# Shared experts moved out of the front steps: 14 units ahead of the routed blocks, 18 beside the merges

## The chip, the core and the metric

The kernel runs on one core of one Trainium2 chip. The metric is the device time in microseconds of one execution; lower is better. Engines are named TensorE (PE), VectorE (DVE), ScalarE (ACT), GpSimd (POOL) and SyncE (SP).

## What is computed

One decoder layer on x of 16 x 128 tokens of width 256, all in float32: latent attention, then a gated long convolution over a context, then a mixture of experts. Each part adds to x. The parts that matter here, cut from the reference:

```python
x = x + _L0_attn_ref(_layernorm(x), ...)                       # attention, 16 batches
x = x + _L0_xattn_ref(ctx_2048, ctx_2048, _layernorm(x), ...)  # convolution, 16 heads of 8 columns
x = x + _L0_ffn_ref(_layernorm(x), ...)

scores = softmax(x @ gate_w.T)
topk_w, topk_ids = top_k(scores, 6)              # 6 of 16 experts, weights made to sum to 1
out = sum over experts e of combine[:, e] * swiglu(x, w13[e], w2[e])   # I = 176
out = out + swiglu(x, sw13, sw2)                 # shared expert, width 352
```

The shared expert is split into two experts of width 176 (`NS = 2`, numbers 16 and 17), so that each has the shape of a routed one.

## The kernel before

Three stages follow one another, each engine with its own order of work written out by hand and joined by semaphores.

**Attention** (0 to about 234 us) runs over the 16 batches, stores x2 in DRAM and splits the expert weights into high and low parts. The change leaves it as it is.

**Front steps** (from 239.5 us). There are 16 tiles of 128 tokens (a tile is one head `h`: 8 positions of each of 16 batches). `all_steps` calls `step(cur, x, sh, nx)` 18 times with four tiles in flight: `cur` has its convolution (`conv` on TensorE into two banks, `mix` on VectorE, `add_slots` on TensorE), `x` gets x3 (`make_x3`, `norm_x3`), is turned (`turn_x3`), rounded (`round_x3`, `rest_x3`) and gated (`gate`, `gate_exponent`, `gate_weights`), `sh` gets its ranks (`rank`, `place_rows`), its six scatters of rows into the experts' regions in DRAM (`scatter` on GpSimd, L643) and the two shared experts (`up`, `silu`, `hidden`, `turn_h`, `round_h`, `rest_h`, `down`, `finish`), whose sum with x3 SP stores as the output (`store_out`). `nx` is loaded, normed (`q_statistics`, `norm_q`) and turned (`turn_q`), and `make_kv` forms its products. GpSimd also computes the reciprocal deviations (`rstd_of`, L631 and L633).

**Hand-over.** After the last tile's ranks `count_rows`, `make_table`, `turn_table` and `read_table` form the table of which expert each block belongs to; SP waits for all scatters and the table, then loads the first x blocks.

**Blocks.** `FULL` = 96 blocks of 128 routed rows and 16 more with each expert's last rows, `NBLK` = 112. `all_blocks` runs a pipeline: `up_block` of the current block, `turn_block_h` of the one before, `turn_block_x` of the one two ahead, `down_block` of the one two before. SP loads x blocks up to 12 ahead (`AHEAD`), each slot being reused when the scatter-add of its last block has landed. GpSimd adds each result into one of three arrays in DRAM with an indirect scatter-add (L666): out itself and two accumulators.

**Merges.** At the end GpSimd adds both accumulators into out, four parts of 512 KB each, in DRAM (`add_part`, L671), every part of the second after the same part of the first.

The front step and the block step on TensorE, in their order:

```python
conv(cur,0); conv(cur,1); rank(sh); up(sh,0); up(sh,1); conv(cur,2); turn_x3(x); turn_h(sh)
conv(cur,3); add_slots(cur,0); gate(x); down(sh); turn_q(nx); add_slots(cur,1)

up_block(cur); turn_block_h(h); turn_block_x(x); down_block(y)
```

Lines: `conv` L1419, `add_slots` L1428, `turn_x3` L1437, `rank` L1452 and L1453, the three-product helper L1245 to L1247 (gate and all up products), turned hidden rows L1464, down products L1469 to L1473, `turn_q` L1403, `turn_block_x` L1549, `make_kv` L381, hidden products L1091 to L1095, the y copy `take_y` L833.

## Time and profile before

| | us |
|---|---|
| median of 3 runs | 734.71 |
| lowest to highest | 734.47 to 735.55 |
| the profiled execution | 735.7 |
| its span | 734.0 |

| engine | busy us | share |
|---|---|---|
| TensorE matmul | 645.9 | 88% |
| VectorE | 506.7 | 69% |
| ScalarE | 375.7 | 51% |
| GpSimd | 421.1 | 57% |

The span is shorter than the profiled execution by 1.7 us. Rows give the start and the length in microseconds on the span's own clock. A time in square brackets behind a row of the timeline is the idle time of the engine ahead of it, with what ended it. Matmuls overlap, so their cost is read from start to start. [...]

### The profile page before, as it was taken

The page shows a single profiled execution, that of the slowest core. Times are in us where ns is not written, and L with a number is a line of the kernel's source. Part 1 is how long each engine was busy: PE and PEld are TensorE (multiplying, and loading weights), DVE is VectorE, ACT ScalarE, POOL GpSimd, SP SyncE. Part 2 cuts the span into 40 slices and gives each one's busy share as a digit, 9 for nine tenths or more (in the row PEclk, how much of TensorE's full clock was granted, in tenths as well). Part 3 has the DMA queues.
Part 4 walks back from the last instruction along what each step waited for, and adds up shares of the span by engine and source line. Part 5 has one row for each costly group of instructions (what it writes and reads, how often), then busy time and mean ns, then how long its engine had stood idle before and what let it go on. Part 6 is the DMA issues. An engine that isn't in the chain of part 4 may idle for free.

```text
span 734.0 us, 16128 instructions
## 1 busy us (share of the span) xinstructions
PE 645.9 (88%) x4614; PEld 591.4 (81%) x4614; DVE 506.7 (69%) x1568; ACT 375.7 (51%) x1056; POOL 421.1 (57%) x470
## 2 busy tenths in 40 slices
PE   3899999999995899999999998499999999999920
PEld 2788888888884687887888887399999999999910
DVE  3798989989885588788787885256666666666610
ACT  2677777777771033334333334156666666666610
POOL 6546455464540145656656656256887777777751
PEclk9999999999996899999999999599999999999965
DMA  3293323223221023333333322489898888888767
GB/s 111 69 300 115 98 67 86 86 81 98 74 78 54 26 89 102 103 119 101 102 118 104 114 81 93 145 151 174 142 142 145 138 135 136 139 136 137 100 103 164
DMA packets 67788, 83.57 MB, mean 114 GB/s; under 512 B 7953, under 2 KB 61841, under 8 KB 67217
## 3 DMA queue, kind: packets, MB, share of 16 engines
q0 software_dynamic: 21376, 32.31, 25.2%
q1 hardware_dynamic: 46352, 50.51, 24.5%
q8 instruction: 32, 0.52, 0.3%
q14 instruction: 28, 0.22, 0.1%
HBM read 43.53 MB, written 43.45 MB: 119 GB/s over the span
## 4 chain that ended last, share of the span: by engine, by line
PE 71%; DVE 9%; DMA 6%; POOL 5%; issue 5%; ACT 3%; SPq 0%; POOLq 0%; DVEq 0%; ACTq 0%
PE bank L1428 7%; PE bank L1245 5%; PE bank L1246 5%; PE bank L1247 5%; PE bank L1326 5%; PE bank L1464 5%; PE bank L1419 4%; PE bank L1302 4%; PE bank L1549 3%; PE bank L1340 3%; PE bank L1469 2%; DMA routed_rows<-scratch,slots 2%; PE bank L1272 2%; PE bank L1470 2%; PE bank L1471 2%
## 5 line engine op out<-in xcount | busy, mean ns | idle before, releaser
L666 POOL DMA_INDIRECT routed_sum<-scratch x74 | 114.8, 1551 | 31.2 <-ACT scratch L833 14.6
L643 POOL DMA_INDIRECT routed_rows<-scratch,slots x96 | 103.9, 1082 | 26.2 <-issue 26.2
L1093 DVE SCALAR_TENSOR_TENSOR scratch<-scratch,bank 128x176 f32<-128x176 f32 x112 | 44.7, 399 | 87.7 <-ACT scratch L816 87.7
L1245 PE MATMUL bank<-wu_hi,xT_hi 128*128 (+1 forms) x288 | 96.0, 333 | 0.6 <-DVE xT_lo L1217 0.6
L1246 PE MATMUL bank<-wu_lo,xT_hi 128*128 (+1 forms) x288 | 93.7, 325 | 0.0
L1247 PE MATMUL bank<-wu_hi,xT_lo 128*128 (+1 forms) x288 | 93.3, 324 | 0.0
L727 ACT ACTIVATE scratch<-bank,nmax 128x128 f32<-128x128 f32 x256 | 72.0, 391 | 18.1 <-DVE nmax L926 17.8
L666 POOL DMA_INDIRECT out_x<-scratch x38 | 59.0, 1553 | 34.9 <-ACT scratch L833 27.1
L1428 PEld LDWEIGHTS bank<-ident,scratch 128*128 128x128 f32 x576 | 68.1, 192 | 4.2
L816 ACT ACTIVATE scratch<-bank 128x176 f32<-128x176 f32 x112 | 35.7, 318 | 69.3 <-PE bank L1247 68.7
L1428 PE MATMUL bank<-ident,scratch 128*128 128x128 f32 x576 | 69.5, 275 | 0.0
L1326 PEld LDWEIGHTS bank<-scratch 128*128 128x128 f32 x512 | 63.7, 192 | 1.9 <-issue 1.2
L1326 PE MATMUL bank<-scratch 128*128 128x17 f32 x512 | 61.8, 253 | 1.0 <-DVE scratch L919 1.0
L1464 PE MATMUL bank<-ident,scratch 128*128 128x128 f32 x288 | 53.8, 278 | 9.8 <-DVE scratch L1092 9.6
L1419 PE MATMUL bank<-scratch 128*128 128x256 f32 (+1 forms) x192 | 61.5, 446 | 0.8 <-ACT lent_rest L779 0.7
L1245 PEld LDWEIGHTS bank<-wu_hi,xT_hi 128*128 128x128 f32 x288 | 54.8, 190 | 2.0 <-issue 1.6
L1246 PEld LDWEIGHTS bank<-wu_lo,xT_hi 128*128 128x128 f32 x288 | 54.8, 190 | 0.0
L1247 PEld LDWEIGHTS bank<-wu_hi,xT_lo 128*128 128x128 f32 x288 | 54.7, 190 | 0.0
L1469 PE MATMUL bank<-wd_hi,hT_hi 128*128 (+1 forms) x144 | 51.4, 357 | 2.4 <-DVE hT_lo L1106 2.2
L833 ACT COPY scratch<-bank 128x256 f32<-128x256 f32 x112 | 42.1, 376 | 19.3 <-PE bank L1473 18.4
L1464 PEld LDWEIGHTS bank<-ident,scratch 128*128 128x128 f32 x288 | 38.4, 142 | 16.1 <-DVE scratch L1092 13.4
L1217 DVE TENSOR_TENSOR xT_lo<-bank,xT_hi 128x256 fp32r<-128x256 f32 x112 | 46.6, 416 | 5.7 <-ACT xT_hi L825 5.7
(185 smaller groups left out, 1770.6 us busy)
## 6 DMA issues: line engine op xcount, KB each, us to landing
scratch<-routed_rows SPq DMA_DIRECT2D x112, 136.5 KB, 2.6
scratch<-in_w_up SPq DMA_DIRECT2D x16, 396.0 KB, 3.2
scratch<-in_w_dn SPq DMA_DIRECT2D x16, 288.0 KB, 3.8
routed_sum<-pad_row SPq DMA_DIRECT2D x2, 2176.0 KB, 12.2
scratch<-in_x SPq DMA_DIRECT2D x32, 128.0 KB, 2.1
out_x<-routed_sum POOLq DMA_DIRECT2D x8, 512.0 KB, 9.4
scratch<-in_ctx_t SPq DMA_DIRECT2D x16, 192.0 KB, 2.5
routed_rows<-pad_row SPq DMA_DIRECT2D x17, 136.5 KB, 3.8
```

The lines of the kernel that those rows point to most:

```text
L643: g.indirect_dma_start(xs, bass.IndirectOffsetOnAxis(ap=slots[:, t.p * 8 + k:t.p * 8 + k + 1], axis=0), rows[t.p], None).then_inc(x_scatte ...
L666: g.indirect_dma_start(targets[b % ARRAYS], bass.IndirectOffsetOnAxis(ap=ids, axis=0), y_out[b % Y_BUFS], None, compute_op=ALU.add).then_i ...
L727: ins = a.activation(probs[:, (s % 8) * P:(s % 8 + 1) * P], score_b[r][:, (s % 4) * P:(s % 4 + 1) * P], ACT.Exp, bias=nmax[:, s:s + 1])
L1217: v.tensor_tensor(xT_lo[b % 2][:, :, :], xb_b[b % 2][:, 0:D].rearrange("p (c n) -> p c n", c=DC), xT_hi[b % 2][:, :, :].bitcast(F32), ALU. ...
L1245: mm(out_ap, s_hi, m_hi, start=first, stop=False, skip_group_check=True)
L1246: mm(out_ap, s_hi, m_lo, start=False, stop=False, skip_group_check=True)
L1247: return mm(out_ap, s_lo, m_hi, start=False, stop=last, skip_group_check=True)
L1326: ins = mm(pv_b[:, o:o + DH + 1], probsT[:, q:q + P], vals[:, h, :], start=True, stop=True)
L1419: ins = mm(conv_b[u % 2][:, 0:cols], toep_in[t.p][:, (lc - mc) * P:(lc - mc + 1) * P], kv[t.p][:, o:o + cols], start=(mc == 0), stop=(mc = ...
L1428: ins = mm(sums[:, lc * P:(lc + 1) * P], z[lc][:, s * GP:(s + 1) * GP], ident[:, :], start=(s == 0), stop=(s == SLOTS - 1), skip_group_che ...
L1464: ins = nc.tensor.transpose(dst[:, j * P:(j + 1) * P], src[:, j * P:(j + 1) * P], ident[:, :])
L1469: mm(dst, hi, wd_hi[:, cols], start=begin, stop=False, skip_group_check=True)
```

## The change

- The front steps lose the shared experts, the `out_sb` sum and two of the 18 steps. The convolution has four banks in place of two. `add_slots(x, 1)` and the gate of a tile move into the next step, x3 is turned at the end of a step, the ranks come after the next tile's convolutions. `make_kv` is split into two halves at two places. The first scatter of a tile is issued one step ahead of the other five; `rows`, `slots` and the x2 loads have three buffers. Token ids are computed once for all tiles, ahead of the steps.
- SP stores x3 itself as the output (`store_x3`) and the normed tile in a DRAM scratch (`store_xn`), two stores of 128 KB a tile in place of one.
- The pipeline of blocks becomes one of 144 units: 14 shared units of the first 7 tiles (`EARLY`), the 112 routed blocks, 18 shared units of the other 9 tiles (`LATE`). A tile's two units share one x (one load from the scratch, one turn, one y bank). The routing of the last two tiles and the table lie inside the first ten unit steps.
- Results of shared tiles are added into out by accumulating DMAs of GpSimd: `join_early` ahead of the routed scatter-adds, `join_late` behind the merges, each when its part of out has both merges. The merges are cut by heads instead of by batches; out is the third target and no longer the first.

The core of the diff:

```diff
+EARLY = 7
+LATE = HS - EARLY
+XS = NBLK + HS
+UNITS = NBLK + NS * HS
-    targets = [out_rows] + accs
+    targets = accs + [out_rows]
-        conv_b = banks[5:7]
+        conv_b = [banks[5], banks[6], banks[0], banks[1]]
+        units = []
+        for t in range(EARLY):
+            units += shared_units(NS * t, t, t)
+        for b in range(NBLK):
+            units.append(Unit(NS * EARLY + b, EARLY + b, True, True, b - FULL if b >= FULL else None, None, b))
+        for t in range(EARLY, HS):
+            units += shared_units(NBLK + NS * t, NBLK + t, t)
...
             # SP
+            def load_tile(t, x):
+                sp.wait_ge(xn_stored[t.r], t.third * 16 + 16)
+                sp.dma_start(x_blk[x % AHEAD][:, 0:D], x3n_dram[t.n]).then_inc(x_blk_loaded[x % AHEAD], 16)
...
             # GpSimd
             def step(cur, x, sh, nx):
+                begun = tile(cur.n - 3)
+                if begun:
+                    scatter(begun, 1, 3)
+                if nx:
+                    rstd_q(nx)
+                if begun:
+                    scatter(begun, 3, TOP)
                 if x:
-                    rstd_of(x, x3_mv, x3_stats, x3_rstd, 1)
+                    rstd_x3(x)
                 if sh:
-                    scatter(sh, 0, 3)
...
+                    scatter(sh, 0, 1)
+            scatter(tile(HS - 3), 1, 4)
+            rstd_x3(tile(HS - 1))
+            scatter(tile(HS - 3), 4, TOP)
+            scatter(tile(HS - 2), 0, TOP)
+            scatter(tile(HS - 1), 0, TOP)
+            def join_early(t):
+                pool.wait_ge(y_taken, t.n + 1)
+                pool.wait_ge(out_stored[t.p], t.half * 16 + 16)
+                g.dma_start(out_heads[t.n], y_out[t.n % Y_BUFS], accum_op=ALU.add).then_inc(y_joined[t.n % Y_BUFS], 16)
...
+            def join_late(t):
+                pool.wait_ge(y_taken, NBLK + t.n + 1)
+                pool.wait_ge(out_summed[t.n * PARTS // HS], 16 * (ARRAYS - 1))
+                g.dma_start(out_heads[t.n], y_late[t.n - EARLY], accum_op=ALU.add).then_inc(y_late_joined, 16)
...
             # VectorE
+            def step(cur, x, sh, nx):
+                if sh: rest_x3(sh)
+                if nx: q_statistics(nx)
+                mix(cur, 0); mix(cur, 1)
+                if sh: gate_maximum(sh)
+                if cur.n == HS - 1: rest_x(units[0])
+                if nx: toep_diag(nx); make_kv(nx, 0); norm_q(nx)
+                if sh: gate_weights(sh)
+                if x: make_x3(x)
+                mix(cur, 2)
+                if sh: place_rows(sh)
+                if nx: make_kv(nx, 1)
+                if x: norm_x3(x); name_rows(x)
+                mix(cur, 3)
...
             # TensorE
+            def step(cur, x, sh, nx):
+                conv(cur, 0); conv(cur, 1)
+                if cur.n == HS - 1: turn_x(units[0])
+                if sh: gate(sh)
+                if x: add_slots(x, 1)
+                conv(cur, 2); conv(cur, 3)
+                if sh: rank(sh)
+                add_slots(cur, 0)
+                if x: turn_x3(x)
+                if nx: turn_q(nx)
+            add_slots(last, 1)
+            gate(tile(HS - 2))
+            def unit_step(s, cur, h, y, x):
+                if cur: up(cur, expert_of(cur))
+                if s == 1: rank(tile(HS - 2))
+                if s == 2: turn_x3(last)
+                if s == 3: gate(last)
+                if s == 5: rank(last)
+                if s == 6: count_rows()
+                if s == 9: turn_table()
+                if h: turn_h(h)
+                if x: turn_x(x)
+                if y: down(y, expert_of(y))
```

Short conditionals are written on one line here. In the unit steps VectorE has `place_rows` at 1 and 5, `rest_x3(last)` at 2, `gate_maximum` at 3, `gate_weights` at 4, `begin_table` at 6, `end_table` at 7 and `read_table` at 9; ScalarE has `round_x3(last)` at 2 and `gate_exponent(last)` at 3.

## Rows read from the trace of the kernel before

**Rows 1.** The page's first part: busy time, share of the span, instructions.

```profile
PE 645.9 (88%) x4614; PEld 591.4 (81%) x4614; DVE 506.7 (69%) x1568; ACT 375.7 (51%) x1056; POOL 421.1 (57%) x470
```

**Rows 2.** The page's 40 slices of 18.35 us, TensorE's busy tenths.

```profile
PE   3899999999995899999999998499999999999920
```

**Rows 3.** Windows: stretch, its length, busy us (instructions) per engine, PEclk, DMA share, GB/s.

```profile
416.00:429.30 13.30, 12.64 (x90) 11.11 (x89) 10.83 (x41) 5.07 (x10) 8.11 (x10) 1.00 0.34 110
450.00:460.00 10.00, 6.09 (x40) 5.19 (x40) 7.07 (x36) 4.54 (x9) 7.69 (x8) 1.00 0.33 111
460.00:475.00 15.00, 6.45 (x26) 4.85 (x27) 3.25 (x12) 1.33 (x3) 4.21 (x5) 0.57 0.41 125
479.08:697.35 218.27, 218.19 (x1636) 214.83 (x1635) 135.11 (x438) 135.13 (x435) 167.00 (x108) 1.00 0.85 139
730.00:734.00 4.00, 0.00 (x0) 0.00 (x0) 0.00 (x0) 0.00 (x0) 0.00 (x0) 0.50 0.00 0
```

**Rows 4.** Timeline of TensorE over one steady front step: start, length, engine, line, operation.

```profile
420.59 1.24 PE L1419 MATMUL bank<-scratch 128*128 128x256 f32 x4
...
422.03 0.41 PE L1245 MATMUL bank<-wu_hi,xT_hi 128*128 128x352 f32 x1
...
424.04 1.03 PE L1419 MATMUL bank<-scratch 128*128 128x256 f32 x4
425.16 0.44 PE L1437 MATMUL bank<-ident,scratch 128*128 128x128 f32 x2
...
426.65 1.46 PE L1419 MATMUL bank<-scratch 128*128 128x384 f32 x4
...
430.54 0.36 PE L1469 MATMUL bank<-wd_hi,hT_hi 128*128 128x256 f32 x1
...
431.80 0.38 PE L1403 MATMUL bank<-ident,lent_rest 128*128 128x128 f32 x2
...
434.03 1.24 PE L1419 MATMUL bank<-scratch 128*128 128x256 f32 x4
```

**Rows 5.** Groups by line, 320 to 426.5 us (eight steps): busy us, mean ns, idle.

```profile
L1106 DVE TENSOR_TENSOR hT_lo<-bank,hT_hi 128x512 fp32r<-128x512 f32 x8 | 5.5, 683 | 0.0
L1091 DVE TENSOR_TENSOR scratch<-scratch,bank 128x176 f32<-128x176 f32 x16 | 5.4, 336 | 0.0
```

**Rows 6.** Timeline of GpSimd over one step.

```profile
330.09 0.18 POOL L631 TENSOR_TENSOR ve<-x_mv,eps 128x1 f32<-128x1 f32 x1 [3.31 <-DVE x_mv L987]
...
332.45 0.96 POOL L643 DMA_INDIRECT routed_rows<-scratch,slots  x1 [0.30 <-issue]
...
338.34 1.61 POOL L643 DMA_INDIRECT routed_rows<-scratch,slots  x1 [0.30 <-issue]
343.83 0.18 POOL L631 TENSOR_TENSOR ve<-x_mv,eps 128x1 f32<-128x1 f32 x1 [3.88 <-DVE x_mv L987]
```

**Rows 7.** The page's DMA issues: count, KB each, median us to landing.

```profile
scratch<-in_ctx_t SPq DMA_DIRECT2D x16, 192.0 KB, 2.5
```

**Rows 8.** Timeline of VectorE: both products of make_kv.

```profile
338.30 1.55 DVE L381 TENSOR_TENSOR scratch<-scratch 128x640 f32<-128x640 f32 x2
```

**Rows 9.** The chain that ended last, at the end of the blocks: start, length, piece.

```profile
695.58 0.16 PE bank L1245
...
697.35 0.16 PE bank L1245
...
701.59 0.38 ACT scratch L833
...
703.81 3.83 DMA out_x<-scratch
```

**Rows 10.** Timeline of ScalarE at the last gate.

```profile
454.46 1.28 ACT L791 ACT_TABLE_LOAD   x1
```

**Rows 11.** The chain that ended last, at the hand-over: row starts, first x block.

```profile
468.46 1.26 SPq L403
...
469.92 2.13 DMA scratch<-routed_rows
```

More of the change, by code:

```diff
@@ L503, in _ @@
-            all_steps(step)
+                ahead = tile(cur.n + 2)
+                if ahead and ahead.n > 2:
+                    load_x2(ahead)
+                if x:
+                    store_x3(x)
+                if ahead:
+                    load_toep(ahead)
+                if x:
+                    store_xn(x)
+                if ahead:
+                    load_ctx(ahead)
+                if cur.n == HS - 2:
+                    sp.wait_ge(conv_done, 4 * (HS - 1))
+                    for n in range(4):
+                        load_tile(tile(n), n)
@@ L1232, in _, with unit_step @@
-            dve.wait_ge(table_made, 2)
-            rest_block_x(0)
-            rest_block_x(1)
-            all_blocks(block_step)
+            last = tile(HS - 1)
+            rest_x3(tile(HS - 2))
+            make_x3(last)
+            gate_maximum(tile(HS - 2))
+            gate_weights(tile(HS - 2))
+            norm_x3(last)
+            name_rows(last)
+            expert = []
+            def unit_step(s, cur, h, y, x):
+                if s == 1:
+                    place_rows(tile(HS - 2))
+                if cur:
+                    b = cur.block
+                    if b is not None and b % 8 == 0:
+                        if b == 0:
+                            dve.wait_ge(table_made, 2)
+                        expert.extend(eight(dve, experts, b, 0, E - 1) if b < FULL else range(b - FULL, b - FULL + 8))
+                    hidden(cur, None if b is None else expert[b])
+                if s == 2:
+                    rest_x3(last)
+                if s == 3:
+                    gate_maximum(last)
+                if s == 5:
+                    place_rows(last)
+                if h:
+                    rest_h(h)
+                if x:
+                    rest_x(x)
+                if s == 4:
+                    gate_weights(last)
+                if s == 6:
+                    begin_table()
+                if s == 7:
+                    end_table()
+                if s == 9:
+                    read_table()
@@ L1585, in _, with expert_of, unit_step @@
-            pe.wait_ge(table_made, 2)
-            turn_block_x(0)
-            turn_block_x(1)
-            all_blocks(block_step)
+            last = tile(HS - 1)
+            add_slots(last, 1)
+            gate(tile(HS - 2))
+            expert = []
+            def expert_of(u):
+                return u.expert if u.expert is not None else expert[u.block]
+            def unit_step(s, cur, h, y, x):
+                if cur:
+                    b = cur.block
+                    if b is not None and b < FULL and b % 8 == 0:
+                        expert.extend(eight(pe, experts, b, 0, E - 1))
+                    up(cur, expert_of(cur))
+                if s == 1:
+                    rank(tile(HS - 2))
+                if s == 2:
+                    turn_x3(last)
+                if s == 3:
+                    gate(last)
+                if s == 5:
+                    rank(last)
+                if s == 6:
+                    count_rows()
+                if s == 9:
+                    turn_table()
+                if h:
+                    turn_h(h)
+                if x:
+                    turn_x(x)
+                if y:
+                    down(y, expert_of(y))
```

589 lines of the change are left out of this document (286 added, 303 removed).

## The prediction

> **What bounds the kernel now.** I read the page's totals first: TensorE is busy 645.9 us, 88% of the span [rows 1]. The slices say where the rest is: near nine tenths everywhere, except at the hand-over from the front steps to the blocks and in the last two slices [rows 2]. So there are two holes, and the question is what each is made of. The windows answer it [rows 3]. In a steady front step TensorE, VectorE and GpSimd are busy 12.6, 10.8 and 8.1 us of 13.3. [...] In the block stage (479 to 697 us) TensorE is busy for all of 218 us, with DMA at 0.85. After that the DMA engines alone merge partial sums until 730 us, and nothing moves in the last 4 us. Front steps and blocks are both bound by TensorE; the hand-over (the last routing, the table, the first loads) and the merges are chains in which TensorE has nothing to do.
>
> The reader should see that the shared experts' TensorE work is bound to the front steps and so lies where TensorE is full anyway. Moved to both holes, it costs nothing there as far as it fits.
>
> **Step period, removed work.** One steady step on TensorE runs from 420.59 to 434.03, 13.44 us [rows 4]. Shared work in it: both up products 422.03 to 424.04 = 2.01; the turned hidden rows with the wait before them, 425.60 (end of the x3 turn) to 426.65 = 1.05; the down products 430.54 to 431.80 = 1.26. Left: 13.44 - 4.32 = 9.1 us. VectorE has 10.8 us busy per step [rows 3]; the shared part is (5.4 + 5.5)/8 for two groups, eight steps each [rows 5] and about 1.0 for the two smaller products, the sum into out_sb and the id increment, together 2.35, so 8.5 busy. Its chained one-column operations leave gaps of about 0.03 to 0.1 us each, and its first operation of a step (rest_x3) now waits for norm_x3, TensorE's turn and ScalarE's copy, some 1.3 us after norm_x3 with 0.9 us of VectorE work beside it: about 9.5 us. GpSimd still issues six scatters and two rstd pairs. From one rstd to the end of the sixth scatter is 330.09 to 339.95 = 9.86 us, plus the 0.30 idle that stands ahead of each scatter = 10.2 [rows 6]. So with the shared work gone GpSimd is next, and VectorE close behind. I take **10.2 us**. If the sixth scatter lasted like the others it would be 9.5; that is the lower end. The upper end, 11.5, is the case in which the rings of VectorE and GpSimd wait for one another as they do at 343.83, where GpSimd's rstd waited 3.88 us [rows 6].
>
> Queues moved past: SP now stores x3 and the normed tile in each step (two transfers of 128 KB) ahead of the ctx load. I put this at nothing: from norm_x3 to the next make_kv VectorE has about 3.9 us of other work, against a landing of 2.5 [rows 7] behind one store's issue. If the cover fails it costs about 0.5 us a step, inside the upper end. Scatter 0 of a tile goes one step ahead of the other five; three row buffers give the landing a whole step, so no wait is expected. SP's wait for the convolutions before it loads the first tiles has only stores of x3 behind it. The seven early joins stand ahead of the scatter-adds on GpSimd, each waiting for a y copy; they are issued during early units, while GpSimd is otherwise idle once its scatters are out, so nothing.
>
> Rule against row: the sixth scatter lasts 1.61 us instead of 0.96, and it starts with make_kv's two 128x640 products, which end 1.5 us later [rows 6, 8]. [...]
>
> **Sum.** The front begins at 239.5 (first conv; unchanged before it, one more small operation each on GpSimd and VectorE under other work).
> - Steps 0 to 2 have no full load of scatters and begin at the low clock: 25 us: three times 9.1, less 4.5 that the tiles not yet in flight leave out, plus some 2.5 for the start at half clock. Steps 3 to 15: 13 x 10.2 = 132.6. End 397.1.
> - The last slot sum (2.0), a gate and the first unit's start: 3.2. Unit 0's up at 400.3.
> - 14 early units. A block costs 218.27/109 = 2.00 us with its turned x and register loads [rows 3]; one without turned x costs 697.35 - 695.58 = 1.77 [rows 9], so a shared unit, with one turn (0.22) per two, is 1.88: 26.3. Beside them the last two tiles' routing: 2.4 us on TensorE (turn, gate, ranks, counts, table). VectorE has gate_weights (nine chained operations, some 1.6 us) and the table's chain (thirteen, some 3 us in two pieces); each of these three bursts costs about 1 us beyond TensorE's slack, and rest_h and hidden of the units queue behind them. ScalarE loads its exp table and then silu's again, 1.28 each [rows 10]: gate_exponent(last) waits for the gate maximum with silu(4) queued behind it, some 2.2 us, and 1 us at silu(0). Together 8.4; bounds 4 and 13. Block 0's up at 435.
> - Routed rows ready? GpSimd has 17 scatters left at 397; the last six wait for the last ranks (about 415), so end near 422 (1.27 each) and land some 2 us later. The registers with the row starts take 1.26 and the first x block 2.13 [rows 11], and with the issues between them and SP's wait for the table 5 us pass: 429.5, wanted at 431. It just fits; I add 1 us. 436.
> - 112 blocks at 2.00: 224, to 660. Scatter-adds take 1.86 us each, with the idle ahead of them (167.0/108 + 0.30 [rows 3]), on GpSimd, still under 2.00.
> - 18 late units at 1.88: the last up starts at 692. From the last up (697.35 before) to the y copy's end is 4.6 us: 696.6 [rows 9].
> - The merges hang on the last block and shift with its up, from 697.35 to 658, so their last landing goes from 730 to 691. Nine late joins queue behind them on GpSimd. Price of a join: between 1.26 (a plain scatter of as many rows, with its gap [rows 6]) and 1.86 us (a scatter-add). At 1.5 the ninth goes out 1.5 us after its y, landing 3.8 later [rows 9], with 0.4 between: 702.3. Bounds: 0 and +4.5 us.
> - The closing stretch without work, 730 to 734 [rows 3]: 4 us. **Span 706.3.**
>
> The profiled execution took 735.7 us against a span of 734.0; the median of runs, 734.71, is 0.7 above that span. I carry the 0.7: **707 us**, 28 less. Check: from the last up to the end, 36.7 us become 14.3, so 22 are saved there. From the first conv to the last up, 457.9 become 452, 5 or 6 saved. Of the hand-over some 12 us of TensorE idling (450 to 475) and 6 or more of half clock go [rows 3]; 16 more turns (3.5 us), 0.5 us more waiting in each of 13 steps and the bursts (6) are paid for it.
>
> **Rivals.**
> 1. *Front step at the low end.* GpSimd's scatters meet no VectorE instruction (9.5 us) and the bursts hide: 707 - 9 - 4 = 694. For it: five of six scatters last 0.96. Against: the sixth does in three steps out of three that I read. 0.13.
> 2. *Two scatters held per step.* Each half of make_kv lengthens one by 0.65 us: 13 x 0.65 = 8.5 us, 715. [...] 0.15.
> 3. *Engines wait for each other, step at 11.5:* 13 x 1.3 = 17, 724. Three engines at 9.1, 9.5 and 10.2 have little slack. Against: four conv banks, three row buffers and the later rank take waits away. 0.10.
> 4. *Routed rows late.* The 17 scatters and the table end after the early units; TensorE idles 4 us or more and its clock drops, as at 460 to 475 [rows 3]: 5 us plus 3 at half clock, 715. Against: 1.5 us of slack in the sum. 0.10.
> 5. *Slower than before: the clock falls in the front steps.* With 9.1 us of work in 10.2, TensorE idles 1.1 us a step. [...] Against: from 450 to 460 TensorE is busy 61% at granted 1.00, and the drop lies in the window with 43% [rows 3]; steps would be at 89%. [...] 0.03.
> 6. *It doesn't do what it says:* late joins serialise behind the merges, or late units wait for x slots held by unfinished adds, so that units and merges do not overlap: up to 24 us back, about 731. Against: the last x slot's block precedes the end by 9 blocks. 0.04.
>
> The forecast itself: 0.45 (700 to 713). **Range** 692 to 724: takes in 1 to 4; left out are 5, 6 and the ends of 1 and 3, near 0.15. A difference of 0.2% (1.5 us) is about what a measurement of this kernel tells from none. Faster 0.95 (all but 5 and part of 6), same 0.01, slower 0.04.
>
> **What would show it.** In the changed kernel's trace: scatters of steps 3 to 15 spaced so that a step is 10.2 us with GpSimd hardly idle; first unit near 400, first routed block near 436, without a gap in TensorE's row and at clock 1.00; blocks still 2.00 us apart; merges near 668 to 691 with TensorE busy beside them; the last join after them. Wrong would be: steps paced by VectorE or by a wait for DMA, a cold stretch at the hand-over, joins or merges that outlast the units by more than 5 us.

## The result and the profile after

| | before | after |
|---|---|---|
| median of runs, us | 735.13 (4 runs) | 710.05 (4 runs, 709.48 to 712.87) |
| ratio to before | 1 | 0.966, 95% interval 0.963 to 0.969 |
| profiled execution, us | 735.7 | 709.48 |
| span, us | 734.0 | 707.7 |
| mean granted clock of TensorE | 0.954 | 0.977 |

The kernel is 25 us faster (0.034 x 735). The forecast was 707 (692 to 724). Below are the page's totals and TensorE in slices of 17.7 us, beside [rows 1, 2].

```profile
PE 643.4 (91%) x4646; PEld 594.4 (84%) x4646; DVE 505.0 (71%) x1569; ACT 347.9 (49%) x1076; POOL 440.5 (62%) x487
...
PE   3799999999998598988988888999999999999994
```

TensorE's busy time is the same to 0.4%: no work went away, the holes did. The 2 and the 0 at the end of [rows 2] are now a 9 and a 4, and where an 8 and a 4 stood at the hand-over nothing is under 8. (In the kernel before, TensorE was busy 61% from 450 to 460 us and 43% from 460 to 475, where the mean granted clock was 0.57 [rows 3].) But of the nine slices ahead of the hand-over (248 to 407 us) six read 8, where [rows 2] have 9 in each: the front steps have become shorter and no longer fill TensorE.

Windows of the kernel after, columns as in [rows 3], PEclk being the granted clock of TensorE as a share of full speed: steady steps, the hand-over, the blocks, merges beside late units, the closing stretch.

```profile
300.00:360.00 60.00, 52.74 (x358) 45.40 (x357) 51.71 (x198) 6.73 (x28) 48.56 (x58) 1.00 0.50 154
410.00:420.00 10.00, 7.12 (x42) 6.81 (x42) 4.03 (x21) 5.20 (x12) 4.37 (x5) 0.83 0.21 69
439.00:660.00 221.00, 221.00 (x1658) 217.97 (x1657) 136.72 (x442) 136.81 (x442) 168.46 (x109) 1.00 0.87 142
680.00:690.00 10.00, 10.00 (x78) 9.90 (x78) 5.08 (x20) 5.39 (x18) 2.39 (x3) 1.00 1.03 213
705.20:707.70 2.50, 0.00 (x0) 0.00 (x0) 0.00 (x0) 0.00 (x0) 0.00 (x0) 0.50 0.00 0
```

In a step TensorE and VectorE are busy 88% and 86%. GpSimd is busy 81%, and that is nearly all it can do: the timeline of GpSimd over one step, against [rows 6], shows it from one power to the same one of the next step, 329.18 to 339.74 = 10.56 us, with nothing but issue gaps of at most 0.30 between the instructions.

```profile
329.18 1.04 POOL L691 TENSOR_TENSOR rstd<-ve,half_neg 128x1 f32<-128x1 f32 x1
330.42 1.17 POOL L707 DMA_INDIRECT routed_rows<-scratch,slots  x1 [0.19 <-issue]
...
334.13 0.77 POOL L689 TENSOR_TENSOR ve<-x_mv,eps 128x1 f32<-128x1 f32 x1
334.98 0.57 POOL L691 TENSOR_TENSOR rstd<-ve,half_neg 128x1 f32<-128x1 f32 x1
...
339.45 0.20 POOL L689 TENSOR_TENSOR ve<-q_mv,eps 128x1 f32<-128x1 f32 x1
339.74 0.57 POOL L691 TENSOR_TENSOR rstd<-ve,half_neg 128x1 f32<-128x1 f32 x1
```

And VectorE's two halves of `make_kv` in the same step, beside [rows 8], with a normalisation (`norm_q`, L1098) between them:

```profile
328.97 0.82 DVE L390 TENSOR_TENSOR scratch<-scratch 128x640 f32<-128x640 f32 x1
330.26 0.41 DVE L1098 TENSOR_SCALAR lent_rest<-scratch,q_mv,rstd 128x256 f32<-128x256 f32 x1 [0.47 <-POOL rstd L691]
...
334.05 0.81 DVE L390 TENSOR_TENSOR scratch<-scratch 128x640 f32<-128x640 f32 x1
```

The addition at 334.13 lasts 0.77 and not 0.20, and ends at 334.90, just behind the product's end at 334.86. The power at 329.18 lasts 1.04 and not 0.57 beside the other half. The sixth scatter of [rows 6], with its 1.61, is gone from this step: much of its price moved to the small operations. Scatters still pay as well. The one at 330.42 begins 0.16 us behind a normalisation, lasts 1.17 and not 0.96, and ends 0.92 behind the normalisation's end. Of the 73 scatters of steps 3 to 14 nineteen last 1.17 or 1.18, and the two longest, of 1.37 and 1.30 us (298.68 and 381.99), each began during a half product and ended 0.91 behind it.

Hand-over, pieces of the chain that ended last (start, length, piece), beside [rows 10, 11]:

```profile
410.66 1.28 ACT L887
...
412.33 1.28 ACT L891
...
415.83 0.18 DVE mask L1168
416.06 0.53 PE bank L1561 x2
...
429.28 4.75 DMA scratch<-routed_rows
434.07 0.44 PE bank L1603 x2
```

TensorE waited 2.88 us for the mask at 416.06, ran at half clock until about 419.7 (matmuls 0.29 apart instead of 0.16), and waited 1.51 at 434.07 for the first block, whose load took 4.75 us where [rows 11] have 2.13.

The end, timeline of GpSimd: first late join, then the other eight.

```profile
690.29 0.99 POOL L774 DMA_DIRECT2D out_x<-scratch  x1 [4.39 <-DMA out_x<-routed_sum]
693.41 7.79 POOL L774 DMA_DIRECT2D out_x<-scratch  x8 [2.13 <-issue]
```

The last merge lands at 692.20. The second join waits for a part of the merges and goes out at 693.41, the others queue behind it at 0.97 each until 701.20, though the last y copy is done at 698.16. The DMA engines' share is 1.08 from 701 to 704 and nothing from 705.2, and the closing stretch without work is 2.7 us.

### The profile page after: what moved, and what is told of

Read it like the earlier page. It is cut to its first block, busy times and chain, and to the rows that moved or that the text cites. A ratio compares the mean times of both kernels' runs of the same rounds, so it can differ in the third digit from the quotient of the medians.

```text
span 707.7 us, 16279 instructions
## 1 busy us (share of the span) xinstructions
PE 643.4 (91%) x4646; PEld 594.4 (84%) x4646; DVE 505.0 (71%) x1569; ACT 347.9 (49%) x1076; POOL 440.5 (62%) x487
## 4 chain that ended last, share of the span: by engine, by line
PE 60%; DMA 11%; POOL 10%; DVE 9%; issue 5%; ACT 3%; SPq 0%; POOLq 0%; DVEq 0%; ACTq 0%
PE bank L1437 6%; PE bank L1356 5%; POOL routed_rows L707 5%; PE bank L1357 5%; PE bank L1358 5%; PE bank L1413 4%; PE bank L1573 4%; PE bank L1603 3%; DMA scratch<-in_ctx_t 3%; DMA out_x<-routed_sum 3%; PE bank L1451 3%; PE bank L1420 2%; PE bank L1383 2%; PE bank L1408 2%; POOL rstd L691 2%
## 5 line engine op out<-in xcount | busy, mean ns | idle before, releaser
L707 POOL DMA_INDIRECT routed_rows<-scratch,slots x96 | 97.6, 1016 | 33.1 <-issue 33.1
L891 ACT ACTIVATE scratch<-bank 128x176 f32<-128x176 f32 x144 | 45.9, 319 | 92.8 <-PE bank L1358 92.1
L1537 PE MATMUL bank<-ident,scratch 128*128 128x128 f32 x576 | 71.7, 279 | 4.9 <-DVE scratch L1133 4.8
L1537 PEld LDWEIGHTS bank<-ident,scratch 128*128 128x128 f32 x576 | 67.0, 192 | 6.5 <-issue 5.7
L1243 DVE TENSOR_TENSOR hT_lo<-bank,hT_hi 128x256 fp32r<-128x256 f32 x144 | 60.2, 418 | 2.0 <-ACT hT_hi L896 2.0
L915 ACT COPY scratch<-bank 128x256 f32<-128x256 f32 x128 | 48.0, 375 | 23.1 <-PE bank L1582 22.4
L1528 PE MATMUL bank<-scratch 128*128 128x256 f32 (+1 forms) x192 | 58.4, 442 | 0.0
L883 ACT CAST x3T_hi<-bank 128x256 fp32r<-128x256 f32 x16 | 6.0, 373 | 106.0 <-PE bank L1546 106.0
L896 ACT CAST hT_hi<-bank 128x256 fp32r<-128x256 f32 x144 | 54.1, 376 | 5.2 <-PE bank L1573 5.1
L1573 PE MATMUL bank<-ident,scratch 128*128 128x128 f32 x288 | 55.3, 273 | 1.1 <-DVE scratch L1186 1.1
L1248 DVE TENSOR_TENSOR xT_lo<-bank,xT_hi 128x256 fp32r<-128x256 f32 x128 | 53.2, 416 | 2.1 <-ACT xT_hi L900 2.1
```

The lines of the kernel that those rows point to most:

```text
L707: g.indirect_dma_start(xs, bass.IndirectOffsetOnAxis(ap=slots[:, t.r * 8 + k:t.r * 8 + k + 1], axis=0), rows[t.r], None).then_inc(x_scatte ...
L896: a.copy(hT_hi[:, o:o + 2 * P], hb_b[u.p][:, 0:2 * P]).then_inc(hb_hi_ready, 1)
L1243: v.tensor_tensor(hT_lo[:, o:o + 2 * P], hb_b[u.p][:, 0:2 * P], hT_hi[:, o:o + 2 * P].bitcast(F32), ALU.subtract).then_inc(hb_lo_ready, 1)
L1528: ins = mm(conv_b[u][:, 0:cols], toep_in[t.p][:, (lc - mc) * P:(lc - mc + 1) * P], kv[t.p][:, o:o + cols], start=(mc == 0), stop=(mc == lc))
L1537: ins = mm(sums[:, lc * P:(lc + 1) * P], z[lc][:, s * GP:(s + 1) * GP], ident[:, :], start=(s == 0), stop=(s == SLOTS - 1), skip_group_che ...
L1573: ins = nc.tensor.transpose(dst[:, j * P:(j + 1) * P], src[:, j * P:(j + 1) * P], ident[:, :])
```

## Experiments

Three questions. What sets the front step: GpSimd's own stream, with what VectorE's products add to it, or VectorE? What does the hand-over cost, and why? Is the split into 14 early and 18 late units a good one, and which of units and merges ends last? Ratios are to the kernel before, measured beside it on the same chip; the kernel after stands at 0.966. Two ratios differ for certain only if they are about 0.5% apart (intervals are some 0.3% to either side). "Step" is the mean period of steps 3 to 14, from the first product of `turn_q`; it is 10.46 us in the kernel after.

| run | median us | ratio (interval) | step us |
|---|---|---|---|
| after | 710.05 | 0.966 (0.963 to 0.969) | 10.46 |
| g_op | 721.19 | 0.980 (0.976 to 0.983) | 11.50 |
| v_op | 708.23 | 0.963 (0.959 to 0.966) | 10.35 |
| kv_half | 702.75 | 0.956 (0.952 to 0.959) | 9.90 |
| ctx_first | 713.03 | 0.970 (0.966 to 0.974) | 10.66 |
| adds_v | 702.50 | 0.954 (0.952 to 0.957) | 9.89 |

**1. Two more operations on GpSimd.**

```diff
                 if begun:
                     scatter(begun, 3, TOP)
+                    for i in range(2):
+                        g.tensor_tensor(spare_g[:, i:i + 1], eps[:, 0:1], half_neg[:, 0:1], ALU.pow)
```

> The changed kernel with two more one-column power operations on GpSimd (0.57 us each in the trace) in every front step from step 3 on, behind the fifth late scatter and ahead of rstd of x3. Theory A, GpSimd is what sets the step's length (10.46 us measured): 13 steps of 1.2 to 1.3 us more, so 15 to 17 us more than 710. Theory B, the length is set by the ring through norm_x3, the ctx load and make_kv on VectorE, with GpSimd only close: GpSimd's slack takes part, under 8 us more. Theory C, TensorE sets it: nothing.

Groups of the added line and of the addition for x3 over steps 3 to 14 (busy, mean ns, idle before):

```profile
L720 POOL TENSOR_TENSOR spare_g<-eps,half_neg 128x1 f32<-128x1 f32 x24 | 17.7, 751 | 0.3
L690 POOL TENSOR_TENSOR ve<-x_mv,eps 128x1 f32<-128x1 f32 x12 | 2.2, 180 | 0.0
```

Two operations of 0.75 us make a step 1.04 longer, 11 us in all, where 15 to 17 were expected: less than their 1.5 us. The addition for x3 no longer meets a product (mean 0.18 instead of 0.49), and the other powers meet one less often (0.68 instead of 0.76), but no slack covers the added operations: GpSimd doesn't wait for VectorE ahead of that addition in any of the steps (0.0). It is on the path.

This run also shows a cold TensorE inside the front steps. TensorE waits about 2.07 us for the normalised x3 in six steps; behind three of these waits the clock stays at 1.00, behind the other three (297.53, 365.92 and 388.44) it is at 0.50 for a stretch, the longest one here:

```profile
388.44 0.44 PE L1549 MATMUL bank<-ident,scratch 128*128 128x128 f32 x2 [2.07 <-DVE scratch L1146]
...
390.00:396.00 6.00, 6.00 (x27) 5.72 (x27) 4.88 (x21) 0.36 (x2) 4.92 (x6) 0.50 0.39 126
```

The mean clock of these steps (262.79 to 400.80) is 0.95. In the kernel after no wait of TensorE in them is longer than 1.14 us, and the clock stays at 1.00.

**2. One more operation on VectorE**, a reduction over 640 columns of one tensor in SBUF, about as long as half a `make_kv`. This kernel and the next also wait for the split expert weights ahead of the steps.

```diff
                 mix(cur, 3)
+                if cur.n >= 3:
+                    v.tensor_reduce(spare_v[:, :], wd_hi[:, 0:640].bitcast(F32), AX_X, ALU.max)
```

> The changed kernel with one more VectorE instruction in every front step from step 3 on, behind the last mix: a maximum over 640 columns of one constant SBUF tensor into a spare column, about 0.7 us. Theory A (GpSimd sets the step): VectorE has slack, 0 to 3 us more in all. Theory B (VectorE's ring sets it): 13 x 0.7 = 9 us more.

```profile
L1281 DVE TENSOR_REDUCE spare_v<-wd_hi 128x1 f32<-128x640 f32 x11 | 8.9, 808 | 0.0
L692 POOL TENSOR_TENSOR rstd<-ve,half_neg 128x1 f32<-128x1 f32 x24 | 19.0, 792 | 1.9
L690 POOL TENSOR_TENSOR ve<-x_mv,eps 128x1 f32<-128x1 f32 x12 | 3.3, 271 | 1.5 <-DVE x_mv L1091 1.3
```

It costs nothing: 10.35 us a step, with 0.81 us more work on VectorE, and the time is not told apart from the kernel after. So VectorE has room for 0.8 us more in a step. What the reduction does to GpSimd's small operations this run can't say: in all eleven steps it lies beside two scatters (of 0.96 and 1.17 us, as without it), never beside an addition or a power.

**3. Half a `make_kv` without its second input.** The second half, from tile 3 on, is replaced by that same reduction (the products of half the context are left out). Here it lies where the product lay, beside the addition and the power for x3.

```diff
+                if lc == 1 and t.n >= 3:
+                    v.tensor_reduce(spare_v[:, :], wd_hi[:, 0:640].bitcast(F32), AX_X, ALU.max).then_inc(kv_made, 1)
+                    return
                 pair_products(v, t, lc).then_inc(kv_made, 1)
```

> The changed kernel, but from tile 3 on the second half of make_kv (a product of two SBUF tensors) is replaced by a maximum over 640 columns of one SBUF tensor, so that half of those products is not computed; VectorE's time stays about the same. Theory P, GpSimd's operations are lengthened by VectorE instructions with two SBUF inputs (its add ahead of x3's rstd lasted 0.77 in place of 0.20 us, the power 1.16 in place of 0.57, each beside one half of make_kv): the lengthened add or power beside the second half goes back to its short length, 0.6 us a step, 5 to 8 us less if GpSimd sets the step. Rival: the lengthening comes from something else, or GpSimd doesn't set the step: within 1 us of the changed kernel.

The same groups (powers and the addition for x3), first of the kernel after, over 262.63 to 388.1:

```profile
L691 POOL TENSOR_TENSOR rstd<-ve,half_neg 128x1 f32<-128x1 f32 x24 | 18.2, 757 | 1.9
L689 POOL TENSOR_TENSOR ve<-x_mv,eps 128x1 f32<-128x1 f32 x12 | 5.9, 493 | 1.2 <-DVE x_mv L1090 1.0
```

and of this one:

```profile
L1199 DVE TENSOR_REDUCE spare_v<-wd_hi 128x1 f32<-128x640 f32 x12 | 9.6, 800 | 0.0
L692 POOL TENSOR_TENSOR rstd<-ve,half_neg 128x1 f32<-128x1 f32 x24 | 15.0, 627 | 1.9
L690 POOL TENSOR_TENSOR ve<-x_mv,eps 128x1 f32<-128x1 f32 x12 | 2.6, 220 | 0.7 <-DVE x_mv L1091 0.5
```

VectorE is busy for as long (0.80 for 0.81), but the powers and the addition are shorter by 2 x 0.13 + 0.27 = 0.53 us a step, and the step by 0.56. So it is the product of two SBUF tensors that lengthens these small operations, and that is on the path. The timelines of both kernels show how: an addition or a power that begins behind the start of a product is held to its end, and one that begins clearly ahead of it is not (the power at 281.90, 0.38 us ahead of a product, lasts 0.57). Beside the reduction, whichever begins first, the additions last 0.20 to 0.25 and the powers 0.57. The reduction differs from the product in two things, one input for two and one column written for 640; which of them matters was not tried.

The product isn't the only instruction that lengthens GpSimd's: in the kernel after, eighteen scatters lasted 1.17 or 1.18 us, for 0.96, beside a normalisation (0.41 us), which has one tensor as its input.

**4. The context load ahead of the store of the normed tile.** In the kernel after, VectorE waited 3.4 us in 24 half products for the context.

```diff
+                if ahead:
+                    load_ctx(ahead)
                 if x:
                     store_xn(x)
-                if ahead:
-                    load_ctx(ahead)
```

> The changed kernel with SP issuing the ctx load ahead of the store of the normed tile instead of behind it; the load then waits only for make_kv's second half. It starts about 1.2 us earlier in each step. Theory B (the chain shows the ctx load landing 3.4 to 4.1 us after its issue and make_kv waiting for it in every second step): 0.3 to 0.5 us a step, 4 to 6 us less. Theory A (GpSimd sets the step): at most 2 us less.

```profile
L390 DVE TENSOR_TENSOR scratch<-scratch 128x640 f32<-128x640 f32 x24 | 19.6, 818 | 0.1
L691 POOL TENSOR_TENSOR rstd<-ve,half_neg 128x1 f32<-128x1 f32 x24 | 17.1, 712 | 1.9
L689 POOL TENSOR_TENSOR ve<-x_mv,eps 128x1 f32<-128x1 f32 x12 | 9.2, 765 | 0.3
L689 POOL TENSOR_TENSOR ve<-q_mv,eps 128x1 f32<-128x1 f32 x12 | 5.6, 470 | 0.3
```

The wait for the load is gone (0.1 us idle) and the step is 0.2 us longer; the time, 0.970 for 0.966, is just about told apart. Without the wait a half product meets the addition for x3 in every step (0.77 us in the mean, as long as the held one at 334.13), where the kernel after, with 0.49, has it in half of them. The addition for q lengthens too, from 0.30 to 0.47 in the mean. Neither theory had this.

**5. The additions of eps moved to VectorE.** Each goes right behind the statistics it belongs to.

```diff
             # VectorE, behind q_statistics and behind make_x3
+                dve.wait_ge(stats, t.n + 1)
+                v.tensor_scalar(ve[:, second:second + 1], mean_var[:, 1:2], EPS, None, ALU.add).then_inc(eps_added[second], 1)
             # GpSimd
-                pool.wait_ge(stats, t.n + 1)
-                g.tensor_tensor(ve[:, second:second + 1], mean_var[:, 1:2], eps[:, 0:1], ALU.add).then_inc(eps_added[second], 1)
```

> The two additions of eps ahead of the powers leave GpSimd; VectorE does each right behind the statistics it belongs to. Theory P (GpSimd's own stream sets the step; its two additions last 0.50 and 0.27 us in the mean, with up to 0.1 us around each): the step falls from 10.46 to 9.5 to 9.7 us, 13 steps give 10 to 12 us, 698 to 700 us. Rival W (VectorE and GpSimd wait for one another in a ring, and an operation that changes sides shortens nothing): the step stays above 10.3 and the time at 708 or more.

Groups over steps 3 to 14, then the window of steady steps:

```profile
L705 POOL DMA_INDIRECT routed_rows<-scratch,slots x73 | 76.5, 1048 | 27.4 <-issue 27.4
L689 POOL TENSOR_TENSOR rstd<-ve,half_neg 128x1 f32<-128x1 f32 x24 | 14.3, 596 | 2.6 <-DVE ve L1092 2.2
...
300.00:360.00 60.00, 56.11 (x380) 48.49 (x380) 56.10 (x222) 7.09 (x30) 45.46 (x49) 1.00 0.50 159
```

702.5 us: 1.2% less than the kernel after, on the same work (698 to 700 were expected). GpSimd's additions (0.79 us a step) are gone and its powers are at 0.60. The step fell by 0.57 only, for the next bound is close: GpSimd now idles 27.4 us ahead of its 73 scatters, where the kernel after has 21.1, and waits for VectorE's `ve`; TensorE and VectorE are both busy 94%. Scatters still pay: twelve of them last 1.18 and nine 1.25 to 1.53.

**6. The hand-over: the table loads.** A first try took the gates' exponent for the last two tiles from Sigmoid (weights of tiles 14 and 15 differ):

```diff
-                a.activation(g_exp[:, 0:E], gates, ACT.Exp, ...
+                a.activation(g_exp[:, 0:E], gates, ACT.Exp if t.n < HS - 2 else ACT.Sigmoid, ...
```

> The changed kernel, but ScalarE uses the sigmoid in place of the exponential for the gates of tiles 14 and 15, whose weights are therefore others; if both functions and silu share a table, no table is loaded between the first units. Theory H: the gap at the hand-over (TensorE idle from 412.7 to 416.1 us, then at half clock) comes from two table loads of 1.28 us that ScalarE does around gate_exponent(last) with silu(4) queued behind them: 4 to 6 us less than 710. Rival: VectorE's gate weights and the ranks behind them make the gap, or the routed rows' own chain takes it up again: 0 to 1.5 us less.

710.27 us, 0.963 (0.958 to 0.967). Its timeline of ScalarE still has both loads:

```profile
411.69 1.28 ACT L887 ACT_TABLE_LOAD   x1
413.37 1.28 ACT L891 ACT_TABLE_LOAD   x1
```

So it tells nothing apart: around the last gate, loads of 1.28 us stand ahead of Sigmoid and ahead of the silu behind it (411.69 and 413.37), as around the exponent in the kernel after (410.66 and 412.33). The second try used Identity, which adds 16 (`lift`) to each logit and so leaves out the routing weights of tiles 14 and 15; the same experts are chosen. The timeline of ScalarE in this run has one load from 380 us on, 1.28 at 403.23 ahead of the first silu, and none at the last gate (Identity at 411.41, the next silu at 412.10):

```diff
-                a.activation(g_exp[:, 0:E], gates, ACT.Exp, bias=g_max[:, 0:1], ...
+                a.activation(g_exp[:, 0:E], gates, ACT.Identity if last else ACT.Exp,
+                             bias=lift[:, 0:1] if last else g_max[:, 0:1], ...
```

> [...] Theory H (the two loads of 1.28 us stand in the chain between the last gate and the ranks, for which TensorE waited 3.3 us at half clock afterwards): the first routed block comes 3 to 5 us earlier and the time falls to 705 to 707. Rival (the chain's length is VectorE's, or the routed rows are late in any case): less than 1 us, 709 to 711.

706.59 us, 0.959 (0.957 to 0.962). From the last `turn_q` to the first routed block's up it is 46.85 us, in the kernel after 49.53 (388.10 to 437.63): 2.7 less, where 3 to 5 were expected. TensorE is busy 9.51 us from 410 to 420, at full clock, but then it waits longer for the first block:

```profile
410.00:420.00 10.00, 9.51 (x73) 9.18 (x74) 7.01 (x34) 4.54 (x17) 6.36 (x7) 1.00 0.30 100
...
431.58 0.69 PE L1607 MATMUL bank<-ident,scratch 128*128 128x128 f32 x2 [2.14 <-DMA scratch<-routed_rows]
```

Without the two loads the gap of 2.88 us is gone, and with it the half clock after it. A part was given back at once: TensorE waits 2.14 us for the rows, and from 432 to 434 it runs at 0.50 of its clock. The routed rows are late by themselves: the last scatter goes out at 422.95 in this kernel and at 424.53 in the one after, and the first block's up comes 13.0 and 13.1 us behind it.

**7. Both edits, with the real exponent.** The exponent made from silu: y = logit - maximum - 1, s = silu(y)/y, exponent = s/(1 - s). The diff shows only ScalarE's part; VectorE gets six small operations more in each of the two tiles, and the additions of eps as in experiment 5. The timeline of ScalarE has one load from 380 us on, 1.28 at 392.44 ahead of tile 14's silu; at the last gate (406.25) there is none.

```diff
+                if t.n >= HS - 2:
+                    a.activation(soft[:, E:2 * E], soft[:, 0:E], ACT.Silu).then_inc(gate_exp, 1)
+                    return
```

> The additions of eps on VectorE, and the exponents of the last two tiles made from silu (y = logit - maximum - 1, s = silu(y)/y, exponent = s/(1 - s)), six small operations of VectorE more per tile and no table load. It computes everything. If the effects of the two single edits add up, with 0.8 us more of VectorE's chain for each of the last two tiles: 694 to 698 us. If theory P or H falls, 702 or more.

702.49 us, 0.954 (0.952 to 0.956): no gain over the additions alone, where 694 to 698 were expected. The timeline of TensorE says where it went, first of `adds_v`, then of this kernel:

```profile
409.74 0.61 PE L1565 MATMUL bank<-mask,before 128*128 128x16 f32 x2 [2.87 <-DVE mask L1172]
```

```profile
410.29 0.40 PE L1589 MATMUL bank<-mask,before 128*128 128x16 f32 x2 [1.40 <-DVE mask L1196]
...
427.61 0.44 PE L1631 MATMUL bank<-ident,scratch 128*128 128x128 f32 x2 [2.39 <-DMA scratch<-routed_rows]
```

The gap at the last mask halved, and the clock is 1.00 behind it, where `adds_v` is at 0.50 from 411 to 415. But the longer chain of tile 14 opened two gaps ahead (1.28 us at 398.12 and 0.85 at 399.59, then 0.50 of its clock from 400 to 402), and at the first block `adds_v` waits 0.22 us where this one waits 2.39. The last scatter starts at 418.50 in the one and at 418.72 in the other, and the first routed block's up at 430.76 and 430.47. In all four kernels that block follows the last scatter by 11.8 to 13.1 us, whether the last mask makes TensorE wait 2.9 us, 1.4 or not at all. With a faster front the routed rows are the path of the hand-over.

**8. The first block's load.** One early join is issued ahead of the last tile's scatters, four wait until the first routed block has landed.

```diff
+            join_early(tile(0))
             scatter(tile(HS - 1), 0, TOP)
-            for n in range(EARLY):
+            for n in range(1, EARLY):
+                if n == 3:
+                    pool.wait_ge(x_blk_loaded[EARLY % AHEAD], 16)
                 join_early(tile(n))
```

> On top of the kernel with the additions on VectorE and the exponents from silu: the early join of tile 0 is issued in GpSimd's idle time ahead of the last tile's scatters, and the joins of tiles 3 to 6 wait until the first routed block has landed. Theory C (the first block's load took 4.5 us instead of 2.13 because four joins move beside it): the load takes 2.1 to 3 us, TensorE's wait for it (2.39 us) falls below 1, and the time falls by 1.5 to 2 to 700.5 to 701. Rival (eight block loads of 136 KB and the cleared rows of padding fill the DMA engines by themselves): the load stays above 4 us, the wait at 2 or more and the time within 1 us of 702.5. If the held joins keep ScalarE's y copies waiting, a gap appears after the first block and the time is 703 or more.

Pieces of the chain, first of `adds_silu`, then of this kernel: last scatter's landing, the first block's load.

```profile
418.72 2.71 DMA routed_rows<-scratch,slots
...
423.06 4.50 DMA scratch<-routed_rows
```

```profile
421.29 2.67 DMA routed_rows<-scratch,slots
...
425.52 3.35 DMA scratch<-routed_rows
```

702.89 us, 0.952 (0.949 to 0.955): not told apart from 0.954. The load became 1.15 us shorter, so the joins beside it had a part in its length. Why it stays over the 2.13 of [rows 11] is open. The rival was that eight block loads behind one another fill the DMA engines, but the kernel before issues the same eight, and its first landed in 2.13:

```profile
469.92 3.98 SPq L511 DMA_DIRECT2D scratch<-routed_rows  x8
```

Two joins still go out from 422.25 to 424.35, just ahead of the load at 425.52. TensorE's wait fell from 2.39 to 1.45. From the last `turn_q` to the first block's up it is 48.4 us instead of 48.9: half a microsecond. The last scatter starts 38.0 us behind the last `turn_q` instead of 37.1, which took most of the gain back. Why it is later was not tried.

**9. The split.** Early tiles 6, 7 (the kernel after), 8 and 12. For 12, SP also waits with tile 8 and on until the convolutions are done.

```diff
-EARLY = 7
+EARLY = 6        # 8 in early8, 12 in early12
```

> EARLY = 6: 12 early and 20 late units. The routed x rows land when they did (434 us), so TensorE waits there 1.9 x 2 = 3.8 us more. Theory U: 2 to 4 us more than 710. Theory M: the routed blocks start no later, one join more on GpSimd: 0 to 2 us more; below 710 only if fewer early joins matter.

> The changed kernel with 8 tiles early and 7 late... in full: EARLY = 8, so 16 early and 16 late units. Theory M, the end is set by the merges and the joins queued behind them on GpSimd: the routed blocks start about 2 us later (two units of 1.88 less the 1.5 us wait for routed rows that they fill), the merges too, one join of about 1 us less: 0 to 2 us more than 710. Theory U, the end is set by the last unit and its own join: the filled wait is gained, 1.5 us less.

> EARLY = 12 with SP waiting for the last slot sums before it loads x slots 8 to 11: 24 early and 8 late units. Theory M: blocks and merges 17 us later, five joins fewer (-5): about 12 us more than 710, and TensorE ends some 10 us ahead of the merges. Theory U (merges are cheap or would be hidden anyway): within 2 us of 710.

(The label both_moved is a name left over; it is the kernel with 6.) The last two columns and the y copy are times in the span.

| early tiles | median us | ratio (interval) | last y copy | last merge lands | last join issued |
|---|---|---|---|---|---|
| 6 | 714.96 | 0.969 (0.964 to 0.973) | 707.8 | | 709.0 |
| 7 | 710.05 | 0.966 (0.963 to 0.969) | 698.2 | 692.2 | 701.2 |
| 8 | 712.05 | 0.966 (0.961 to 0.972) | 696.5 | 694.6 | 703.2 |
| 12 | 724.96 | 0.984 (0.979 to 0.989) | 696.6 | 710.9 | 715.5 |

Timeline of GpSimd with 12 early tiles, then with 6, then TensorE's wait in the latter:

```profile
711.41 0.99 POOL L776 DMA_DIRECT2D out_x<-scratch  x1 [9.31 <-DMA out_x<-routed_sum]
712.58 2.92 POOL L776 DMA_DIRECT2D out_x<-scratch  x3 [0.18 <-issue]
```

```profile
708.06 0.95 POOL L774 DMA_DIRECT2D out_x<-scratch  x1 [1.36 <-ACT scratch L915]
...
437.21 0.69 PE L1603 MATMUL bank<-ident,scratch 128*128 128x128 f32 x2 [4.93 <-DMA scratch<-routed_rows]
```

With 12, nothing is left for TensorE beside the merges: it ends 14 us ahead of them. The merges hang on the last routed block, and land 18.7 us later, as much as the ten more units ahead of it take (10 x 1.88). With 6, TensorE waits 4.93 us for the first routed rows and the last join waits for the last y. Both cost more than was expected: 12 early tiles 15 us for 12, and 6 early tiles 5 us for 2 to 4. Between 7 and 8 the ratios show no difference. At the end the last join goes out 1.2 us behind the last y copy with 6 early tiles, 3.0 with 7, 6.7 with 8 and 18.9 with 12; at the hand-over TensorE waits 4.93 us for the rows with 6, 1.51 with 7 and not at all with 8. So 7 or 8 is the balance.

## Why the prediction was right, and where it was not

The time (710.05 for 707) lies in the range and in the main case (700 to 713), and the main mechanism held: the units fill both holes, and most of TensorE's idle time at the hand-over and all of it beside the merges is gone. Several terms had the wrong make-up. Step by step:

- **Front step, 10.2 forecast: 10.46.** GpSimd sets it, as said (experiments 1 and 2). What failed is the working of the 10.2: it took one scatter held by `make_kv` as in [rows 6], the other five as they are in that one step, and no change of the small operations. In the trace of steps 3 to 14 no scatter lasts 1.61, but nineteen last 1.17 or 1.18, eighteen of them beside a normalisation, and two 1.30 and 1.37; the mean is 1.03. Additions lengthen by up to 0.70 and powers by 0.47 to 0.62, up to two in a step. The rival of two held operations had the mechanism, but expected scatters to be held: the second half holds up an addition or a power in ten of twelve steps, the first half one in six of them and a scatter in some others. It gave 10.85; the trace lies between. Thirteen steps took 136.0 us (262.63 to 398.65) for 132.6.
- **The queue moved past, "nothing": wrong.** The context load behind two stores lands 3.4 to 4.1 us after its issue in every second step, where [rows 7] have 2.5 for the median, and VectorE waited 3.4 us in twelve steps. The cover of 3.9 us did fail. It cost nothing all the same, since VectorE had slack and the wait kept the product off GpSimd's additions: without it the step is 0.2 longer (experiment 4).
- **Steps 0 to 2, 25 us: about 24**, from a first convolution at 239.0 instead of 239.5. This gave 1.9 us back, so that unit 0 came at 401.1 for 400.3.
- **Early units, 8.4 us extra and 1 for the rows: 10.2.** Between the two ups (401.08 and 437.63) lie 36.55 us, 26.3 of them the fourteen units. The term was near, its make-up was not: three bursts of 1 us and the table loads were one gap of 2.88, half clock behind it (3.6 us at half speed, a loss of some 1.8), which the forecast did not have, a wait of 1.05 at 405.02 behind the first load of silu's table (402.38), and waits of 1.51 and 0.56 around the first block's rows. With the 2.4 of routing work these make up the 10.2. The granted clock was 0.83 from 410 to 420, after 2.88 us of idling. Removing the table loads removed both (experiment 6).
- **Routed rows, "just fits", +1: 1.51 late.** The last scatter's end was forecast near 422 and came at 425.5: GpSimd stood still for 4.56 us ahead of the last tile's first scatter at 418.20, until the ranks were there, so the gap of the table loads held up the rows too. The first block's load, priced at 2.13 from [rows 11], took 4.75: there the DMA engines were at 0.48 in the span of that load before, here they are at 0.99. So the rows landed at 434.03 and not 429.5. TensorE was itself later than forecast and ready for them at 432.56, so most of these 4.5 us was hidden.
- **Blocks 2.00 and scatter-adds: 2.003**, TensorE busy 221.00 of 221.
- **Merges, 691: landed at 692.20.** Late units beside them stay at full clock with the DMA engines at 1.03 and take 1.88 us each, as forecast. The merges take 21.4 us from their first issue (670.85), before 22 (707.93 to 730).
- **Joins, 1.5 us each: 0.97.** The forecast let the joins run behind their y and had the last landing at 702.3, 2.7 early. In the trace eight of them queue behind the merges' parts from 693.4 and the last is issued 3 us after its y is there; with the 3.8 us of [rows 9] to its landing that is 705.0. The closing stretch was 2.7 and not 4, which returned half of that.
- **Clock in the steps (rival 5; an estimate of 8 us a step, from 9.1 us of work at half clock against 10.2):** it did not occur in the kernel after, where the granted clock is 1.00 in the steps with TensorE busy 88%. The rival wasn't an idle one, though: in experiment 1, with TensorE busy 84% from 262.79 to 400.80 and single waits of 2.07 us, the clock fell three times. Its price was too high: each time the clock was back within the step or in the next one, and no step of that run is longer than 12.1 us.

The sum is 1.4 us short of the span (706.3 for 707.7). From start to end its misses are -1.9 (start and steps 0 to 2), +3.4 (steps 3 to 15), -0.8 (to unit 0), +0.85 (early units and rows), -0.1 (blocks and late units), +1.1 (from the last y to the last landing) and -1.3 (closing stretch); they cancel in part, so the total is closer than its terms, which is luck. The other 1.7 of the 3 us at the median are the difference between the median and the span: 0.7 was carried, and 2.35 measured.

## What to carry to other kernels

When work is moved off the bounding engine, price the next engine's stream instruction by instruction, and price the small ones too: the 0.2 us additions here were easy to move and gave 1.2% (experiment 5). Before taking a wait away, ask which instruction of another engine the freed one will then lie beside (experiment 4: the addition for x3 rose from 0.49 to 0.77 us in the mean); before shortening a chain at a hand-over, ask which other chain ends beside it. For work that fills two holes, find the split at which both of the ends it feeds arrive together, and look at the DMA engines' share before pricing a load from a quiet stretch.

The additions on VectorE beat both kernels: 702.5 us, 0.954 of the kernel before (0.952 to 0.957). The variants with silu and the moved joins give the same within their intervals and are more code.

## What the runs showed of the hardware

- In steps 3 to 14 of the kernel after, a one-column addition on GpSimd lasted 0.18 to 0.25 us where it was not held and 0.62 to 0.90 where it was, beside VectorE's product of two SBUF tensors (0.81 us); a one-column power lasted 0.57, and 1.04 to 1.19 where it was held. Each of the seven additions and eight powers that began behind a product's start outlasted the product: the addition at 334.13 ended 0.04 us behind it, the power at 329.18 ended 0.43 and the scatters at 298.68 and 381.99 ended 0.91 behind it. The power at 281.90, which began 0.38 ahead of the product, was not held. In experiment 3 a reduction of 0.80 us with one input held up no addition (0.20 to 0.25 beside it) and no power (0.57).
- In the same steps a scatter that began 0.15 us behind the start of a normalisation (128 x 256, one tensor as input, 0.41 us) lasted 1.17 us instead of 0.96 and ended 0.92 behind it.
- In the kernel after, TensorE's granted clock fell from 1.00 to 0.50 behind 2.88 us of idling, for about 3.6 us (416.06 to 419.7); at half speed that made the gap dearer by an estimated 1.8 us. The length of one gap didn't say whether that happened: behind a gap of 1.40 (experiment 7) the clock stayed at 1.00, in the same run it fell to 0.50 behind gaps of 1.28 and 0.85 close to one another (398.12 and 399.59), and in experiment 1 it fell to 0.50 behind three gaps of 2.07 or 2.08 and stayed at 1.00 behind three others.
- At the last gate ScalarE loaded a table (1.28 us) ahead of the gate's function and again ahead of the next silu where that function was the exponent (410.66 and 412.33 in the kernel after) or Sigmoid (411.69 and 413.37 in `sigm`), and not at all where it was Identity (`ident_gate`) or Silu (`adds_silu`).
- In the kernel after, two scatters of 128 rows behind one another, neither held, started 1.26 us apart (0.96 and 0.30 idle; 337.21 and 338.47), and eight plain accumulating DMAs of 128 KB took 7.79 us of GpSimd from 693.41 on, 0.97 each.
